# Sums of squares, roots and a copy reordered in the slot that holds the gelu

### What is the reference?

```python
for i in range(DEPTH):                      # 6
    x = attn_layer(shift_tokens(x), Wqkv[i], q_scale[i], k_scale[i], Wo[i]) + x
    x = ffn_layer(shift_tokens(x), ln_g[i], ln_b[i], W1[i], b1[i], W2[i], b2[i]) + x

# attn_layer
q = l2norm(q) * qs;  k = l2norm(k) * ksc
q = q * cos * scale + rotate_half(q) * sin * scale
k = k * cos / scale + rotate_half(k) * sin / scale
out = local_attention(q, k, v)              # softmax over the window before and its own
return out.reshape(b, n, INNER) @ Wo
# ffn_layer
a, gate = jnp.split(xn @ W1 + b1, 2, -1)    # xn: layernorm of x
return a * jax.nn.gelu(gate, approximate=False) @ W2 + b2
```

### Which lines change?

In a gelu slot TensorE's sums of squares stand directly behind the transposes of the probabilities and ahead of the output projection. ScalarE computes all three parts of the root there ahead of the gelu and its table loads, and no longer copies the probabilities out of PSUM; VectorE does so, between `outputs` and `own_part`. In every slot, VectorE's `own_part` (the rotary product) moves ahead of `center` and `keep_variance`, which occur in the two slots behind the gelu slot.

```diff
 # ScalarE, slot
-                    if span.live(s - 3):
+                    if span.live(s - 3) and burst is None:
                         copy_pt(l, s - 3)
                     if burst is not None:
+                        if span.live(s):
+                            for part_of in range(3):
+                                root_of(l, s, part_of)
                         act.preload_act_table_set("gelu_and_others")
                         gates(l * B + burst)
                         act.preload_act_table_set("natural_log_exp_and_others")
-                    if span.live(s):
+                    if span.live(s) and burst is None:
                         root_of(l, s, 0)
                         root_of(l, s, 1)
...
-                    if span.live(s):
+                    if span.live(s) and burst is None:
                         root_of(l, s, 2)
 # TensorE, slot
                         t_p(l, s - 3, span)
+                    gelu = span.batch(s, 8) is not None
+                    if gelu and span.live(s):
+                        sum_squares(l, s, span)
                     if not after_gelu and span.live(s - 5):
                         out_proj(l, s - 5)
-                    if span.live(s):
+                    if not gelu and span.live(s):
                         sum_squares(l, s, span)
 # VectorE
+                def copy_pt(l, n):
+                    dve.wait_ge(pt_done, l * U + n + 1)
+                    dve.tensor_copy(flat(pT[:, :, :]), t_psum[:, :]).then_inc(pt_read, 1)
...
                         outputs(l, s - 4)
+                    if span.batch(s, 8) is not None and span.live(s - 3):
+                        copy_pt(l, s - 3)
+                    if span.live(s):
+                        own_part(l, s)
                     b = span.batch(s, 1)
                     if b is not None:
                         center(l * B + b)
                     b = span.batch(s, 2)
                     if b is not None:
                         keep_variance(l * B + b)
-                    if span.live(s):
-                        own_part(l, s)
```

### Where does the old version spend its time?

One profiled execution on the slowest core, in us unless ns is written; L12 is line 12 of the kernel. 1 busy time (PEld: TensorE's weight loads), 2 busy tenths in 40 slices (PEclk: granted clock), 3 DMA queues, 4 the chain that ended last, 5 costly groups with the idle time before them and its releaser, 6 DMA issues.

```text
span 4091.1 us, 166553 instructions
## 1 busy us (share of the span) xinstructions
PE 3726.4 (91%) x68864; PEld 2417.9 (59%) x68864; DVE 2893.2 (71%) x4178; ACT 2850.1 (70%) x4630; POOL 2588.2 (63%) x1946
## 2 busy tenths in 40 slices
PE   3888975999999999989999999999899999999997
PEld 1344423666666666666666666666566666666664
DVE  3665634777777777767777777777777777777775
ACT  3466754777777777767777677777777777777774
POOL 2221205776777777776767777767767777777773
PEclk6799987999999999999999999999999999999998
DMA  0000003655555555555555555555555555555553
GB/s 29 2 3 3 3 22 111 169 156 155 162 157 166 153 158 155 160 160 163 159 149 162 156 168 155 157 157 162 166 153 157 153 166 158 167 155 159 156 158 103
DMA packets 371294, 548.42 MB, mean 134 GB/s; under 512 B 57680, under 2 KB 268240, under 8 KB 370128
## 3 DMA queue, kind: packets, MB, share of 16 engines
q1 hardware_dynamic: 370512, 537.37, 45.9%
HBM read 21.50 MB, written 4.19 MB: 6 GB/s over the span
## 4 chain that ended last, share of the span: by engine, by line
PE 44%; DVE 14%; issue 7%; ACT 6%; DMA 5%; SPq 4%; POOL 4%; DVEq 0%; POOLq 0%; ACTq 0%
PE s_psum L1365 6%; PE ov_psum L1395 5%; DVE qk_t L1555 4%; PE qk_psum L1457 4%; PE ow_psum L1418 3%; PE qk_psum L1468 3%; SPq L982 3%; PE ov_psum L1344 3%; PE t_psum L1406 3%; DVE z L1540 3%; PE qk_psum L1309 2%; PE qk_psum L1311 2%; PE qk_psum L1310 2%; DMA swapped<-xn 2%; PE t_psum L1331 2%
## 5 line engine op out<-in xcount | busy, mean ns | idle before, releaser
L1092 POOL TENSOR_TENSOR swapped<-swapped,rope 128x512 f32<-128x512 f32 x768 | 1108.4, 1464 | 875.3 <-DMA swapped<-xn 864.6
L1555 DVE SCALAR_TENSOR_TENSOR qk_t<-norms,z 128x1024 f32<-128x1024 f32 x384 | 611.8, 1593 | 6.1 <-DMA norms<-rnx 2.8
L1190 ACT ACTIVATE v_in<-t_psum 128x512 f32<-128x512 f32 x384 | 228.3, 594 | 514.0 <-PE t_psum L1333 514.0
L1098 POOL TENSOR_TENSOR z<-z,swapped 128x512 f32<-128x512 f32 x384 | 580.6, 1512 | 0.0
L1100 POOL TENSOR_TENSOR z<-z,swapped 128x512 f32<-128x512 f32 x384 | 531.9, 1385 | 0.0
L1562 DVE TENSOR_REDUCE mx<-s_psum 128x8 f32<-128x512 f32 x384 | 265.6, 692 | 369.8 <-PE s_psum L1365 364.0
L1540 DVE TENSOR_TENSOR z<-qk_psum,rope 128x1024 f32<-128x1024 f32 x384 | 466.5, 1215 | 17.1 <-ACT xn L1155 17.1
L1155 ACT ACTIVATE xn<-qk_psum 128x1024 f32<-128x1024 f32 x384 | 392.0, 1021 | 78.2 <-PE qk_psum L1311 73.3
L1395 PEld LDWEIGHTS ov_psum<-v_sh,pT 64*32 64x32 f32 x12288 | 324.5, 106 | 203.5 <-issue 203.4
L1395 PE MATMUL ov_psum<-v_sh,pT 64*32 64x65 f32 x12288 | 382.7, 220 | 41.2 <-DMA v_sh<-v_in 18.4
L1160 ACT ACTIVATE ln_std<-xn 128x1024 f32<-128x1024 f32 x384 | 407.4, 1061 | 12.2
(11 more groups left out here) (154 smaller groups left out, 8020.1 us busy)
## 6 DMA issues: line engine op xcount, KB each, us to landing
swapped<-xn SPq DMA_DIRECT2D x768, 256.0 KB
norms<-rnx SPq DMA_DIRECT2D x1536, 128.0 KB
v_sh<-v_in SPq DMA_DIRECT2D x384, 195.0 KB
v_sh<-v_in SPq DMA_DIRECT2D x288, 65.0 KB
stage<-in_w_qkv SPq DMA_DIRECT2D x72, 128.0 KB
ln_x<-xres SPq DMA_DIRECT2D x48, 128.0 KB
ln_x<-xres SPq DMA_DIRECT2D x48, 127.8 KB
w_o<-in_w_o SPq DMA_DIRECT2D x12, 256.0 KB, 3.6
```

Of the source, the lines that this page charges most:

```text
L1092: pool.tensor_tensor(x, x, rope[:, q, 1, :], ALU.mult).then_inc(other_ready, 1)
L1098: pool.tensor_tensor(z[:, k, 0, :], z[:, k, 0, :], swapped[:, k, 0, :], ALU.add).then_inc(z_ready, 1)
L1555: dve.scalar_tensor_tensor(qk_t[:, k, :, WIN:WIN + S], rnb[:, k, :, :], RN_CLAMP, z[:, k, :, :], ALU.max, ALU.mult).then_inc(qk_ready, 1)
```

### How long did it take before?

| what | before |
|---|---|
| median of three runs | 4099.43 us (4093.59 to 4100.45) |
| the profiled execution's own time | 4093.03 us |
| its span in the profile | 4091.1 us |
| TensorE (PE) busy | 3726.4 us, 91% |
| VectorE (DVE) busy | 2893.2 us, 71% |
| ScalarE (ACT) busy | 2850.1 us, 70% |
| GpSimd (POOL) busy | 2588.2 us, 63% |
| mean granted TensorE clock | 0.964 of full speed |

### Did it help?

The edit saved 1.0% of the run time.

| what | before | after |
|---|---|---|
| median of five runs | 4100.45 us | 4060.04 us |
| ratio, 95% interval | | 0.9896 (0.9867 to 0.9926) |
| the profiled execution's own time | 4093.03 us | 4060.04 us |
| its span in the profile | 4091.1 us | 4058.2 us |
| mean granted TensorE clock | 0.964 | 0.964 |

The account below looks back on a forecast made before the run. TensorE was taken to bound the kernel, other engines mattering only where it waits. Gains of 0.25, 0.4 and 0.2 us made 0.85 us per batch, 40 us over 47 batches, cut to 33: 4066 us, range 4030 to 4103.

Parts of the forecast that it names:

- the rotary product ahead of the centering and of the variance: First feed-forward matmuls behind the gelu slot: VectorE's earlier product saves 0.4 us per batch, and 0.2 us one slot on.
- the new wait of ScalarE: Gelu slot: ScalarE waits about 0.85 us, 0.64 us for the sums of squares plus the hand-overs.
- some 0.35 us later: ScalarE's backlog after the gelu slot: 0.85 us of new wait less 0.5 us, some 0.35 us later.
- about 0.25 us at the sums of squares: Sums of squares: VectorE's newton and normalisation start earlier, freeing late outputs; about 0.25 us per batch, then bounded by ScalarE's squares.
- effects between engines: Whole kernel: an allowance taken off the summed gain, lowering it from 40 us to 33 us.
- the gelu slot's new gap is largely paid out of idle time in the next slot: TensorE, gelu slot: its standstill until the squares end is paid from idle time the next slot already had.
- the copy as 0.5 us off ScalarE's backlog: ScalarE, gelu slot: losing the probabilities' copy (0.58 us) counts as 0.5 us against the new 0.85 us wait.

### Why was the prediction right in its time and wrong in some of its terms?

The prediction was 4066 us, and 4060.04 us were measured. Its largest term holds in kind; a smaller one failed, and the errors in the two nearly cancel. A slot is here the program's step for one pair of heads; one slot in eight, the gelu slot, also holds the gelu of a batch.

**The main cause, foreseen: the rotary product ahead of the centering and of the variance.** In the two slots behind the gelu slot, TensorE's first feed-forward matmuls wait until VectorE has read their PSUM for the rotary product. Before, a centering or variance instruction of 0.68 us stood ahead of that product, although what it yields is needed only later. With this one block moved and everything else as before, the kernel took 0.9883 (0.9849 to 0.9917) of the time before; with the whole change it was 0.9896 (0.9867 to 0.9926). The prediction put this at 0.4 us in the first of the two slots and 0.2 us in the second. The move alone shortened them by 0.45 us (11.49 to 11.04) and 0.49 us (9.50 to 9.01): the first size was near, the second less than half of the real one. The named wait for the product, 8.5 us in 22 of these slots over 800 us, is not all of it. On average over 45 batches, the feed-forward matmuls of the first slot started 1.15 us after the start of the transposes that precede them before, and 0.56 us after it with the product moved alone; in the second slot 0.92 and 0.49 us. These are 0.59 and 0.43 us less. In the first slot 0.17 us of this were lost again, as the sums of squares, which stand ahead of the transposes, started that much later.

**The step that failed: the new wait of ScalarE, "about 0.85 us" and so a backlog "some 0.35 us later", and with it "about 0.25 us at the sums of squares" for each batch.** The roots, ScalarE's part of the inverse norms, were brought ahead of the gelu, where ScalarE has to wait for TensorE's sums of squares. The prediction put this wait at about 0.85 us, less 0.5 us for the copy that ScalarE no longer makes. It was 1.15 us on average with the whole change. The prediction let the sums start when ScalarE's squares end, 3.71 us into the gelu slot. But the sums also need VectorE's outputs, and in 30 of 45 gelu slots of the changed kernel these ended later than the squares, at 3.99 us on average. So the sums, though moved up by one place, started at 4.14 us instead of 4.24: the output projection had filled a wait that was there already, and taking it away left TensorE idle. The gelu slot became 0.74 us longer, and ScalarE's next squares ended 0.68 us later than before (13.37 us after the start of the gelu slot instead of 12.69), not 0.35.

What the earlier roots freed is less than that. In the slot behind, VectorE's outputs ended 5.22 us after its start instead of 5.72, and the sums started 0.51 us earlier (5.36 instead of 5.87); the squares and the outputs now end within 0.05 us of each other in 35 of 45 cases, so both hold the sums there. With sums, roots and copy changed and the rotary product left in its old place, the gelu slot became 0.66 us longer and the slot behind it 0.56 us shorter, and the kernel took 1.0028 (1.0000 to 1.0056) of the time before: no gain. An estimate from these numbers: had the sums of the gelu slot started 0.15 us behind the squares, as they start behind the outputs, its gap would have been 0.28 us smaller, about the size of the forecast 0.25 us.

**That the time came out so near is luck.** By the traces, the product's place alone brought 0.97 us for eight slots (70.37 to 69.40) and not 0.6, and the part with sums, roots and copy cost 0.08 us (70.37 to 70.45) where 0.25 us of gain were forecast. The two errors nearly cancel. The 7 us that the prediction took off its sum for effects between engines answer to nothing that a run measured by itself.

**What was right in kind: the gelu slot's new gap is largely paid out of idle time in the next slot.** From the first root on, ScalarE runs through roots, table load, gelu, table load, values, exponentials, copy and squares with hardly a pause (some 0.15 us in all), so the next squares end at about the same moment wherever TensorE's gap lies. With the output projection back ahead of the sums and the roots left ahead of the gelu, the gelu slot fell from 8.33 to 7.61 us and the slot behind it grew from 10.32 to 11.10, with the next squares 13.54 us after the start of the gelu slot beside 13.37; the time stayed at 0.9900 (0.9862 to 0.9937). Moving the roots from behind the gelu to ahead of it does not shorten this chain; the new wait at its head makes it longer.

**Another that failed: the copy as 0.5 us off ScalarE's backlog.** With the copy put back on ScalarE and the rest of the change kept, one gelu slot of the trace has the copy from 2038.54 to 2039.12, and the engine then still waits 0.79 us for the sums. With the roots ahead of the gelu, the copy lies inside that wait and frees next to nothing when it goes: the next squares end 13.43 us after the start of the gelu slot with the copy on ScalarE and 13.37 us without it. Whether its place is worth a few microseconds in some other way the times leave open (0.9914, 0.9890 to 0.9937).

Open as well: the third slot behind the gelu slot became 0.18 us longer with the whole change and 0.17 with the moved product alone. In both, the sums of squares started 0.15 us later in it (4.60 us into the slot instead of 4.45), with VectorE's outputs 0.10 and 0.14 us later; no run isolated why.

### What carries over to other kernels?

In an engine's fixed order, look for an instruction whose reader is far away standing ahead of one that another engine is waiting for; swapping two such blocks here gave the whole gain of a larger change. Before an operation is moved ahead of another one, read whether its own operands are there yet: one that is moved up in front of a wait only strips that wait of its cover. When an engine works through a long chain without a pause, reordering inside the chain does not bring its end forward, and putting an operation that has to wait at its head sends the end back.

### What did the runs show of the hardware?

The normalisation on VectorE, a 128x1024 instruction that reads two tiles in SBUF, took anything from 1.21 to 2.39 us in the changed kernel, while the rotary product of the same size, which reads one of its two inputs from PSUM, always took 1.21 to 1.23. In the 63 normalisations that lay for less than a tenth of their time beside an instruction of GpSimd, the mean was 1.22 us and the longest 1.23. Two cases from the timeline of the changed kernel:

```profile
2015.91 1.22 DVE L1561 SCALAR_TENSOR_TENSOR qk_t<-norms,z 128x1024 f32<-128x1024 f32 x1
2016.11 2.15 POOL L1092 TENSOR_TENSOR swapped<-swapped,rope 128x512 f32<-128x512 f32 x1 [2.43 <-DMA swapped<-xn]
...
2033.94 1.27 POOL L1098 TENSOR_TENSOR z<-z,swapped 128x512 f32<-128x512 f32 x1
2033.98 2.32 DVE L1561 SCALAR_TENSOR_TENSOR qk_t<-norms,z 128x1024 f32<-128x1024 f32 x1
2035.18 2.25 POOL L1100 TENSOR_TENSOR z<-z,swapped 128x512 f32<-128x512 f32 x1
```

Where the two meet, the one that came first keeps its time and the other's is stretched, by up to about a microsecond. In all 68 cases in which the normalisation was first, it took at most 1.23 us; in the 262 in which GpSimd was first, it took 1.75 us on average. In the first pair GpSimd's 128x512 instruction took 2.15 us, in the second VectorE's took 2.32. The Trainium skill ("GPSIMD Engine Reference", "Specifications") states that the two engines share SBUF interfaces and contend where VectorE reads two inputs from SBUF; the trace agrees, 1.22 us undisturbed and up to 2.39 beside GpSimd. The outputs stand behind this instruction on VectorE, so whether the sums of squares wait may also be a matter of when GpSimd's data arrived; no run varied that.
